# Another preparation of the weights in a fused attention and sparse-network kernel: maxima and sums through TensorE, half of one matrix's transposes on TensorE, another order of loads

### What is the reference?

```python
# x: (4, 1024, 512); Wq, Wk, Wv, Wo: (512, 512); W_syn: (2048, 512); W_out: (512, 2048)
def ternary_quant(W):
    scale = jnp.mean(jnp.abs(W))
    q = jnp.clip(jnp.round(W / (scale + 1e-08)), -1.0, 1.0) * scale
    return W + jax.lax.stop_gradient(q - W)

def attention(x):                      # 16 heads of 32, chunks of 128 rows
    q, k, v = x @ Wq, x @ Wk, x @ Wv   # per head; q and k are rotated
    # per chunk: decayed state of the heads before it, plus masked scores @ v
    return rms_norm(attn, rms_w) @ Wo

def network(x):
    z = x @ ternary_quant(W_syn).T + b_syn
    thresh = jax.lax.top_k(z, 204)[0][:, -1:]
    hidden = jnp.where(z >= thresh, jax.nn.relu(z), 0.0)
    return layernorm(x + hidden @ ternary_quant(W_out).T + b_out, gamma, beta)

xn = layernorm(x)
out = x + attention(xn) + network(xn)
```

### Which lines change?

- The maximum over partitions of Wq, Wk, Wv and b_syn: TensorE transposes the column of row maxima to one partition, VectorE takes the maximum there, and a product with a row of ones spreads it. The sums of W_syn and W_out over partitions are products with a matrix of ones. GpSimd has no `partition_all_reduce` left.
- Quarters 1 and 3 of the ternary W_syn are no longer added up by VectorE and transposed by DMA: TensorE multiplies both sign matrices with an fp16 identity and adds them in PSUM (64 products of 128 columns), and ScalarE copies eight banks out. Quarters 0 and 2 go the old way.
- All that belongs to the first two tiles and to W_syn stands in a `prologue` of each engine, ahead of the steps. x tile 0 and the identity are loaded first, then Wq, Wk, Wv, then x tile 1; ScalarE issues the loads of W_syn.
- The high half of Wq is written by VectorE; the first tile's projections take all products with high halves first, and the low halves are waited for only behind them.
- The third quarter's scratch and the fourth's are no longer in the rotation's buffer.
- The threshold of W_out is worked out behind the top-k of the first tile, and not in the middle of it.

```diff
-            def across(dst, src, op, name):
-                nc.gpsimd.partition_all_reduce(dst, src, P, op).then_inc(S[name], 1)
...
+            def row_flipped(k):
+                if k < 3:
+                    pe.wait_ge(S["qkv_abs"], k + 1)
+                else:
+                    pe.wait_ge(S["bsyn_max"], 1)
+                c0 = 24 + k if k < 3 else 40
+                nc.tensor.transpose(p_ffn[0:1, k * P:(k + 1) * P], pc[:, c0:c0 + 1], ident).then_inc(S["row_ready"], 1)
+            def row_spread(k):
+                pe.wait_ge(S["row_top"], k + 1)
+                nc.tensor.matmul(p_wo[:, k:k + 1], ones[0:1, :], tops[0:1, k:k + 1], start=True,
+                                 stop=True).then_inc(S["row_all"], 1)
+            def sums_spread(w):
+                pe.wait_ge(S[f"{w}_abs"], 4)
+                c0 = 0 if w == "syn" else 4
+                nc.tensor.matmul(rowsums[w], ones, pc[:, c0:c0 + 4], start=True, stop=True).then_inc(S[f"{w}_sum"], 1)
+            def syn_flipped(q):
+                for g in range(4):
+                    if q == 3:
+                        pe.wait_ge(S["syn_flat"], g + 1)
+                    for k in range(KB):
+                        at = slice(g * E + k * P, g * E + (k + 1) * P)
+                        for n, signs in enumerate((syn_other[q], syn_t[q])):
+                            pe.wait_ge(S["syn_sign"], q - 1 + n + 1)
+                            last = nc.tensor.matmul(flips[q][g][:, k * P:(k + 1) * P], signs[:, at], ident16,
+                                                    start=n == 0, stop=n == 1)
+                    last.then_inc(S["syn_flip"], 1)
...
+                if n < 3:
+                    halves = ((0, 0), (1, 0), (0, 1)) if b.n == 0 else ((0, 0), (0, 1), (1, 0))
...
+            def prologue():                                  # TensorE
+                first, second = Tile(0, 0), Tile(0, 1)
+                pe.wait_ge(S["ident_loaded"], 16)
+                pe.wait_ge(S["constants"], 5)
+                row_flipped(0)
+                row_spread(0)
+                row_flipped(1)
+                row_spread(1)
+                def third_row():
+                    row_flipped(2)
+                    row_spread(2)
+                projection(first, 0, third_row)
+                projection(first, 1)
+                projection(first, 2)
+                row_flipped(3)
+                row_spread(3)
+                projection(second, 0)
+                projection(second, 1)
+                projection(second, 2)
+                sums_spread("syn")
+                q_transposed(first)
+                pe.wait_ge(S["ident16_ready"], 1)
+                syn_flipped(1)
+                projection(first, 3)
+                syn_flipped(3)
+                for n in range(4, 7):
+                    projection(first, n)
...
+            def prologue():                                  # ScalarE
+                first, second = Tile(0, 0), Tile(0, 1)
+                normalised(first)
+                qkv_sums(0)
+                load_syn(0)
+                load_syn(1)
+                qkv_sums(1)
+                load_syn(2)
+                load_syn(3)
+                normalised(second)
+                qkv_sums(2)
+                qkv_high(1)
+                qkv_high(2)
+                qkv_out(first, 0)
+                sums("syn", (0, 1))
+                qkv_out(first, 1)
+                sums("syn", (2,))
+                qkv_out(first, 2)
+                sums("syn", (3,))
+                qkv_out(second, 0)
+                qkv_out(second, 1)
+                sign("syn", syn_in[1], syn_other[1], syn_thr[1])
+                qkv_out(second, 2)
+                sign("syn", syn_in[1], syn_t[1], syn_thr[0])
+                sign("syn", syn_in[3], syn_other[3], syn_thr[1])
+                sign("syn", syn_in[3], syn_t[3], syn_thr[0])
+                syn_flat(1)
+                qk_high(first)
+                syn_flat(3)
+                sums("out", (0,))
...
+            def prologue():                                  # VectorE
+                first, second = Tile(0, 0), Tile(0, 1)
+                row_stats(first)
+                row_shift(first)
+                row_stats(second)
+                wait(dve, "xh_ready", first, 1, 1)
+                row_shift(second)
+                dve.wait_ge(S["ident_loaded"], 16)
+                nc.vector.tensor_copy(ident16, ident).then_inc(S["ident16_ready"], 1)
+                qkv_weights()
+                syn_weights()
...
+            def prologue():                                  # SyncE
+                load_x(0)
+                load(ident, t_ident, "ident_loaded")
+                for m, W in enumerate((Wq, Wk, Wv)):
+                    load(qkv_in[:, m], W.rearrange("(b p) n -> p b n", p=P), f"qkv_loaded{m}")
+                load_x(1)
+                x_transposed(Tile(0, 0))
+                load_biases()
+                load_x(2)
+                x_transposed(Tile(0, 1))
...
                 if tile0:
-                    mean_abs("out", 4, 18, scale_out, out_thr)
-                    then(nc.vector.scalar_tensor_tensor(so, scale_out, 0.5 * XS / 16384.0, pc[:, 43:44], ALU.mult,
-                                                        ALU.mult))
-                if t:
...
                 if tile0:
-                    ternary_of_signs("out", out_t[2], signs_b, 2)
+                    mean_abs("out", 18, scale_out, out_thr)
+                    then(nc.vector.scalar_tensor_tensor(so, scale_out, 0.5 * XS / 16384.0, pc[:, 43:44], ALU.mult,
+                                                        ALU.mult))
                     wait(dve, "av_done", t, 4, 4)
                     ternary("out", out_in[3], out_t[3], unused, out_thr)
-
+                    ternary_of_signs("out", out_t[2], signs_b, 2)
+            prologue()
             run_steps(dve, step)
```

More of the change, by code:

```diff
@@ L186, in __init__ @@
                 self.half = i + k // 2
-                self.known = isinstance(i, int)
         def wait(eng, name, tile, per, n):
             value = tile.n * per + n
-            if tile.known and value <= 0:
+            if value <= 0:
                 return
@@ L200, in slot @@
         def slot(ring, t):
-            return ring[:, bass.ds(t.n % RING, 1), :].rearrange("p a n -> p (a n)") if not t.known else ring[:, t.n % RING, :]
+            return ring[:, t.n % RING, :]
         def run_steps(eng, step):
-            for s in range(-2, NT + 2):
+            for s in range(NT + 2):
                 step(eng, s // 2, s % 2)
@@ L245, in third_loads, with load_wo @@
                     load(dst, src, "tables_loaded")
+            def load_wo():
                 load(rmsw, rms_w, "wo_loaded")
                 load(wo, Wo.rearrange("(b p) n -> p b n", p=P), "wo_loaded")
[L249 to L256, removed]
@@ L258, in fourth_loads, with x_transposed, qk_transposed @@
-            def fourth_loads():
-                load(dmask, t_dmask, "dmask_loaded")
-                for q in range(2, 4):
-                    load(out_in[q], wt[:, q, :], f"out_loaded{q}")
+            def x_transposed(a):
+                wait(sp, "xh_ready", a, 1, 1)
+                wait(sp, "xl_ready", a, 1, 1)
+                wait(sp, "z_done", a, 4, -4)
+                sp.dma_start_transpose(xT[:, a.par], xhl.rearrange("p a n -> p (a n)")).then_inc(S["xT_ready"], 16)
+            def qk_transposed(b):
+                for m, name in enumerate(("qST", "kST")):
+                    wait(sp, "qk_lo", b, 2, m + 1)
+                    wait(sp, "scores_done", b, 4, 0)
+                    sp.dma_start_transpose(qkst[:, m], qks[:, m].rearrange("p h a d -> p (h a d)")).then_inc(S[name], 16)
@@ L312, in step @@
                 if b:
[L313 to L322, removed]
+                    qk_transposed(b)
+                    if b.n == 1:
                         out_transpose(2, 2)
@@ new lines, in qk_high, with syn_flat @@
+            def qk_high(b):
+                for m in range(2):
+                    wait(act, "rot_step", b, 4, 4)
+                    wait(act, "kST" if m else "qST", b, 16, 0)
+                    src = qk[:, b.par, m * E:(m + 1) * E].rearrange("p (h d) -> p h d", h=H)
+                    nc.scalar.activation(qks[:, m, :, 0:2 + m:1 + m, :], src.unsqueeze(2).to_broadcast([P, H, 2, DH]),
+                                         ACT.Copy).then_inc(S["qk_hi"], 1)
+            def syn_flat(q):
+                for g in range(4):
+                    act.wait_ge(S["syn_flip"], 2 * q - 2 + g + 1)
+                    nc.scalar.activation(wsynT[:, 4 * q + g].rearrange("p k t -> p (k t)"), flips[q][g],
+                                         ACT.Copy).then_inc(S["syn_flat"], 1)
@@ L415, in step @@
                 if a:
[L417 to L436, removed]
+                    normalised(a)
                 if t:
@@ L476, in step @@
                     wait(act, "av_done", t, 4, 4)
```

(109 more changed lines are left out.)

433 lines of the change are left out of this document (178 added, 255 removed).

### What did one profiled run look like?

How to read it: one execution, slowest core, us unless ns; L and a number is a source line. 1 busy time by engine, 2 the same in 40 slices (tenths; PEclk the granted TensorE clock), 3 DMA queues, 4 the chain that set the end, 5 groups by cost and what they waited for, 6 DMA issues and landing times.

```text
span 1062.3 us, 18412 instructions
## 1 busy us (share of the span) xinstructions
PE 966.4 (91%) x6528; PEld 488.2 (46%) x6528; DVE 764.1 (72%) x2149; ACT 558.5 (53%) x708; POOL 703.7 (66%) x623
## 2 busy tenths in 40 slices
PE   1554699999999999999999999999999999999974
PEld 0221345555555554555555555455555555545441
DVE  3375587777777787777777778787777777777763
ACT  5547555456556554455654655445566556544431
POOL 1343567877777777777777777777877777777622
PEclk9877699999999999999999999999999999999977
DMA  9592675544665465464456546545445555555432
GB/s 315 154 216 105 139 133 96 100 91 86 104 109 98 92 110 108 93 101 98 82 98 110 104 87 110 110 90 110 93 88 90 109 103 93 105 110 86 84 50 60
DMA packets 332942, 114.70 MB, mean 108 GB/s; under 512 B 318896, under 2 KB 319152, under 8 KB 331952
## 3 DMA queue, kind: packets, MB, share of 16 engines
q1 hardware_dynamic: 332848, 113.49, 53.7%
HBM read 25.38 MB, written 8.39 MB: 32 GB/s over the span
## 4 chain that ended last, share of the span: by engine, by line
PE 85%; issue 5%; POOL 3%; DVE 2%; ACT 2%; DMA 1%; POOLq 0%; SPq 0%; DVEq 0%; ACTq 0%
PE proj L670 42%; PE p_ffn L719 21%; PE p_wo L773 11%; PE p_av L696 3%; PE p_av L758 3%; PE sbank L687 3%; PE sbank L735 1%; PE sbank L794 1%; DMA area<-in_L_attn_Wk_dram 1%; DVE area L982 1%; PE sbank L804 0%; POOL pair_c L598 0%; DMA area<-hl 0%; PE p_wo L705 0%; POOL xn L572 0%
## 5 line engine op out<-in xcount | busy, mean ns | idle before, releaser
L670 PE MATMUL proj<-wqkv,xT 128*128 128x512 f16 x1152 | 260.7, 386 | 35.1 <-DVE wqkv L860 23.2
L670 PE MATMUL proj<-wsynT,xT 128*128 128x512 f16 x1024 | 246.7, 385 | 9.7 <-ACT v L377 9.7
L719 PE MATMUL p_ffn<-woutT,area 128*128 128x512 f16 x1024 | 234.2, 383 | 9.9 <-DMA area<-hl 9.9
L670 PEld LDWEIGHTS proj<-wqkv,xT 128*128 128x128 f16 x1152 | 114.1, 99 | 169.7 <-issue 44.6
L399 ACT ACTIVATE Pr<-area,c 128x2048 f16<-128x2048 f32 x32 | 64.1, 2002 | 200.6 <-DVE c L976 192.0
L719 PEld LDWEIGHTS p_ffn<-woutT,area 128*128 128x128 f16 x1024 | 101.6, 103 | 119.4 <-DMA area<-hl 10.0
L670 PEld LDWEIGHTS proj<-wsynT,xT 128*128 128x128 f16 x1024 | 93.5, 99 | 135.4 <-issue 44.4
L559 POOL TENSOR_TENSOR hl<-area,hl 128x2048 f16<-128x2048 f32 x30 | 122.3, 4075 | 4.3 <-ACT hl L406 4.3
L917 DVE SCALAR_TENSOR_TENSOR area<-proj,c,gb 128x512 f32<-128x512 f32 x128 | 95.2, 744 | 38.0 <-PE proj L670 35.1
L773 PE MATMUL p_wo<-wo,pair_a 128*128 128x512 f32 x256 | 119.2, 609 | 0.0
L564 POOL TENSOR_TENSOR xhl<-xn,xhl 128x512 f16<-128x512 f32 x32 | 78.4, 2450 | 57.4 <-ACT xhl L424 50.6
(11 more groups left out here) (142 smaller groups left out, 1442.9 us busy)
## 6 DMA issues: line engine op xcount, KB each, us to landing
xr<-in_L_attn_x_dram SPq DMA_DIRECT2D x32, 256.0 KB, 3.2
out_dram<-pair_b SPq DMA_DIRECT2D x32, 256.0 KB, 2.0
area<-in_L_ffn_W_out_dram SPq DMA_DIRECT2D x3, 1024.0 KB, 6.2
woutT<-in_L_ffn_W_syn_dram SPq DMA_DIRECT2D x2, 1024.0 KB, 8.1
area<-in_L_ffn_W_syn_dram SPq DMA_DIRECT2D x2, 1024.0 KB, 11.1
woutT<-in_L_ffn_W_out_dram SPq DMA_DIRECT2D x2, 1024.0 KB, 9.1
area<-in_L_attn_Wq_dram SPq DMA_DIRECT2D x1, 1024.0 KB, 7.7
area<-in_L_attn_Wk_dram SPq DMA_DIRECT2D x1, 1024.0 KB, 9.9
```

The lines of the kernel that those rows point to most:

```text
L670: last = nc.tensor.matmul(bank, xT[:, b.par, k, :], w, start=m == 0, stop=m == len(pairs) - 1)
L719: last = nc.tensor.matmul(p_ffn, hT[:, k, :], woutT[:, k % NB, :], start=k == 0, stop=k == 2 * NB - 1)
```

### How long did it take before?

| | |
|---|---|
| time, median of 3 runs | 1064.4 us (1064.01 to 1065.21) |
| the profiled execution | 1064.04 us, its span 1062.3 us |
| TensorE (PE) busy | 966.4 us, 91% |
| VectorE (DVE), GpSimd (POOL), ScalarE (ACT) busy | 72%, 66%, 53% |
| PE busy in 0 to 150 us | 76.4 us |
| PE busy in 150 to 1000 us | all 850 us, granted clock 1.00 |
| chain of work that ended last | PE 85%, issue 5%, POOL 3%, DVE 2% |

### What was expected?

The prediction took TensorE to bound the kernel from 150 us on, leaving only earlier idle time to win: 8 us by the first z plus 10 us at the restart, 18 us, giving 1046 us, range 1038 to 1055 us.

### Did it help?

New time over old: 0.9822, so faster.

The changed kernel takes 1045.94 us (median of 4 runs, 1045.23 to 1046.75), the kernel before, run beside it, 1064.81 us (1064.01 to 1065.85). The ratio is 0.9822, with a 95% interval of 0.9805 to 0.9839: 18.9 us faster. The execution profiled has a span of 1044.0 us, against 1062.3 us.

A forecast was written before the change was run, and what follows sets the result against it.

The forecast's parts named there:

- That only the start of the steady run could move: Whole kernel: TensorE is busy for all 850 us from 150 us on, so only idle time ahead can be won.
- The first z near 64 to 66 us, 8 us won: Early part: the first z chunks, ending at 73.6 us before, should end near 64 to 66 us, 8 us won.
- the late total of W_syn: W_syn row sums ready at 36.93 us, their total only after 44.98 us: some 8 us for a 0.40 us operation.
- behind six projections in TensorE's list: Prologue: the synapse sum's place in TensorE's list, one of the orders expected to lose part of the early gain; not sized singly.
- 16 that could be won: Early part, up to the first z: 16 us in reach, a good part expected lost to the new orders, leaving 8.
- The first projection some 5 us earlier: Kernel start: TensorE, standing still until 23.16 us behind a maximum at 17.45 us, should begin projecting some 5 us earlier.
- the 1 us of the prediction: Joinings of partitions: with small products in place of GpSimd's operations, each step was to cost under 1 us.
- the wait for x tile 1: Prologue: VectorE waits for x tile 1 behind 3 MB of weights; named among the orders that lose gain, not sized singly.
- TensorE's restart 10 us nearer to the first z: Next step, after the first z: the top-k no longer stops for the W_out total, bringing TensorE's restart about 10 us nearer.
- both obstacles: At the W_out total: the squares' sum behind it on GpSimd, holding TensorE 12.93 us, and the top-k stopping for it.
- The sum of 18 us, 1046 us: Whole kernel: 8 us at the first z plus 10 us at the restart, nothing given back later, so 1046 us.

### Why was the prediction right, and where a step of it missed?

Two moments carry the account. "The first z" is the end of TensorE's first products with the ternary W_syn, and "the restart" is the moment at which TensorE takes up the projections of the third tile, from where it is nearly always busy.

**The main cause.** The change saves 18.9 us mainly because GpSimd's `partition_all_reduce` is gone for the two totals, of W_syn and of W_out. With nothing but these two joinings replaced by products with ones on TensorE, the kernel before took 1046.87 us beside 1064.25 us, 17.4 us less. Each operation itself lasts 0.40 us. What costs is that GpSimd stood idle for 6.85 and 5.83 us ahead of them, although the operands were there, and for 7.0 and 7.2 us behind them, and that the rotation of q and k and the sum of squares stood behind that. The Trainium skill, "GPSIMD Engine Reference", section "Instruction dispatch", says that the first call of a freshly loaded GpSimd kernel pays for loading its code, approximately 6 us, with no visible instruction. The idleness on the way in is of that size (6.85 and 5.83 us, with no instruction in it), but here it stands ahead of later clusters of joinings as well as the first, and as much stands on the way back to ordinary instructions. Whether it is the loading of code, no trace here shows.

**That only the start of the steady run could move** was right. TensorE is busy for 99.5 of the first 150 us and not 76.4, and the time from the restart to the end is 951.7 us, 951.6 before.

**The first z near 64 to 66 us, 8 us won** was right in size: 64.38 us, 9.2 us won. But its reason missed in part. The prediction counted the late total of W_syn, and the total came hardly earlier: its threshold was used at 45.65 us, 45.97 before, since its product stood behind six projections in TensorE's list, as the prediction had feared. What it did not price here was GpSimd's way back, 7.00 us behind the joining. It had held the rotation until 52.38 us, and the rotation held ScalarE's signs of the last quarter for 9.62 us. With the two totals off GpSimd, and that order of signs behind rotation kept, the first z ended at 65.16 us, so taking away the joinings is enough. The changed kernel also frees the signs from the rotation by another scratch; whether that alone would have won this half was not run. The transposes on TensorE had a share: with all quarters transposed by DMA in the changed kernel it took 1049.2 us, 3.3 us more, though that kernel also handled the second quarter third. The prediction set its 8 us against 16 that could be won; it adds up these 16 nowhere, and the two terms that it names, 5 and 8 us, make 13.

**The first projection some 5 us earlier** was the step that failed. It started at 24.03 us, and at 23.16 us before. The later start means little by itself, as two kernels whose work up to there is that of the kernel before started at 22.20 and 23.54 us; the 5 us did not come. The maximum of Wq was indeed some 5 us cheaper to join: 6.5 us before, from the row maxima at 11.4 us to the joined maximum at 17.86 us, and 1.2 us as three small steps of 0.37, 0.27 and 0.58 us, a little over the 1 us of the prediction. But x tile 1 behind 3 MB of weights held VectorE until 17.79 us, so that the high half of Wq was ready only at 22.90 us, and the transposition of x tile 0 landed last, 15.5 us after its issue, where it had taken 8.7 us. With the old order of loads put back the first projection started at 18.42 us and the kernel took 1040.85 us, 5.1 us less than the changed kernel. The prediction named the wait for x tile 1 and then did not let it cost anything at the first projection, and it gave the transposition of x tile 0 no term at all. The Trainium skill, "DMA: Bandwidth & Descriptors", section "Queues, rings and completion order", says that a DMA engine goes in turns through the queue rows that have work for it. The changed kernel loads W_syn from a second queue from 8.33 us on, ahead of that transposition, and its slow landing fits with this; no run took the second queue away alone.

**TensorE's restart 10 us nearer to the first z** was right: 28.0 us behind it and not 37.2, so 9.2 us. With the W_out total alone on TensorE, and the threshold in its old place within the top-k (the choice of the largest z of each row, on VectorE), the kernel before took 1055.65 us beside 1064.25. The prediction had seen both obstacles, the squares' sum behind the joining and the top-k that stops for the total, but put the gain down to the top-k. That alone does not give it. With the joining alone put back on GpSimd, in time for the top-k, the changed kernel took 1051.11 us, 5.2 us more, though the threshold was no later, and the restart came 35.0 us behind the first z: TensorE waits for GpSimd's way back of 6.85 us. Nor was the top-k nothing. In the kernel before it ended at 106.71 us and the squares' sum at 109.82 us, so 3.1 us more is about all that an earlier squares' sum alone could have won, by an estimate from these two times. Both had to go, and one move of the total to TensorE removes both.

**The sum of 18 us, 1046 us** was met (1045.94 us), as the first half came out a little larger than 8 and the second a little under 10. The first half was not made of the parts that were named, so its closeness is in part luck.

**What the rest of the change brings.** With all six joinings off GpSimd, but the old order of the list, the loads and the transposes kept, the kernel took 1043.4 us, a little less than the changed one. So the rest nets nothing, or costs up to 2.5 us. It holds a loss of about 5 us (the order of loads, 1045.94 beside 1040.85 us) and a gain of 2.5 us with the old loads in place (1040.85 beside 1043.4 us, not clear of the spread between runs). How the gain divides between the transposes on TensorE, the new lists, the freed scratch and the high half of Wq on VectorE was not tried one by one.

### What carries over to other kernels?

An operation of another kind on GpSimd is to be priced by the idleness around it, not by its own length: look for gaps that nothing released ahead of it and ahead of the next ordinary instruction, and for who waits behind them. Here a sum over partitions of a few numbers took 0.28 us as a product with ones on TensorE, and a maximum some 1.2 us in three small steps. That holds if TensorE has a place in its list where the operands are ready; the sum of W_syn stood behind six projections, and its product started only 0.4 us before the moment at which GpSimd's joining had started (44.57 and 44.98 us). When loads are put in a new order, follow the small transfers that gate the first computation, as a tile or a transposition behind megabytes of weights can take back what the new order was to win.

### What did the runs show of the hardware that was not expected?

GpSimd pays on both ways: ahead of the joinings (6.85 and 5.83 us of idleness ahead of the two totals in the kernel before, 5.71 us with one joining put back) and again ahead of the first ordinary instruction behind them (6.7 to 7.2 us in the kernel before, 6.85 us with one joining put back). With one joining put back, its result was there before anyone asked for it, and it still took some 13 us of its engine (5.71 + 0.40 + 6.85).

A DMA transposition of x tile 0 (128 rows) took 8.7 us from issue to landing in the kernel before and 9.1 us in the changed kernel with the old order of loads, both next to loads of one queue, and 15.5 us in the changed kernel, next to loads of two. The order of loads differed as well, so the second queue is not shown to be the cause.
